# Two-block sequence kernel: the token difference ahead of the first mixes is taken by GpSimd instead of VectorE

**Profile.** How to read it: one execution, slowest core, us unless ns; L and a number is a source line. 1 busy time by engine, 2 the same in 40 slices (tenths; PEclk the granted TensorE clock), 3 DMA queues, 4 the chain that set the end, 5 groups by cost and what they waited for, 6 DMA issues and landing times.

```text
span 1043.9 us, 11765 instructions
## 1 busy us (share of the span) xinstructions
PE 983.6 (94%) x3298; PEld 500.9 (48%) x3298; DVE 653.6 (63%) x1318; ACT 496.6 (48%) x825; POOL 109.1 (10%) x91
## 2 busy tenths in 40 slices
PE   6999999999999999989999987899999998699998
PEld 2466656665666566654444453333333333334343
DVE  2566566566665566645343357899999998345553
ACT  3433243433334234413444436888888888552211
POOL 1000000000000000000000002233333423300000
PEclk8999999999999999989999978999999999979999
DMA  9400000000000000000000000000000000000000
GB/s 286 177 1 1 1 1 1 1 1 1 0 0 0 0 1 1 1 1 1 0 0 0 0 1 1 1 0 1 0 1 0 1 1 1 0 1 11 10 10 11
DMA packets 3536, 13.68 MB, mean 13 GB/s; under 512 B 784, under 2 KB 1040, under 8 KB 2880
## 3 DMA queue, kind: packets, MB, share of 16 engines
q1 hardware_dynamic: 3488, 13.10, 3.7%
HBM read 12.05 MB, written 1.05 MB: 13 GB/s over the span
## 4 chain that ended last, share of the span: by engine, by line
PE 74%; DVE 11%; issue 7%; ACT 5%; DMA 1%; POOL 1%; SPq 1%; DVEq 0%; ACTq 0%; POOLq 0%
PE bank L356 10%; PE bank L364 6%; PE bank L479 5%; PE bank L489 5%; PE bank L348 5%; PE bank L698 3%; PE bank L682 3%; PE bank L686 3%; PE bank L396 3%; PE bank L337 3%; PE bank L366 2%; PE bank L379 2%; PE bank L378 2%; PE bank L376 2%; PE bank L598 2%
## 5 line engine op out<-in xcount | busy, mean ns | idle before, releaser
L797 ACT ACTIVATE feat<-bank 128x512 f32<-128x512 f32 x128 | 75.7, 596 | 180.3 <-PE bank L356 180.1
L356 PE MATMUL bank<-stack,wfeat 128*128 128x512 f32 x256 | 127.5, 603 | 0.6 <-DVE stack L1283 0.6
L1289 DVE TENSOR_TENSOR scores<-bank,consts 128x384 f32<-128x384 f32 x128 | 71.1, 555 | 55.9 <-PE bank L366 53.3
L1383 DVE TENSOR_TENSOR hh<-bank,hr 128x512 f32<-128x512 f32 x64 | 44.2, 691 | 76.0 <-ACT hr L831 76.0
L364 PE MATMUL bank<-feat 128*128 128x256 f32 x256 | 83.8, 409 | 5.6 <-DVE scores L1289 5.6
L788 ACT ACTIVATE stack<-bank 64x512 f32<-64x512 f32 x64 | 37.8, 590 | 93.4 <-PE bank L348 93.4
L831 ACT ACTIVATE hr<-bank 128x512 f32<-128x512 f32 x64 | 38.1, 596 | 78.3 <-PE bank L479 78.3
L598 PE MATMUL bank<-wk,wrwkv 128*128 128x512 f32 x128 | 63.0, 615 | 11.7 <-DVE wk L1547 10.1
L364 PEld LDWEIGHTS bank<-feat 128*128 128x128 f32 x256 | 40.4, 189 | 58.7 <-issue 38.1
L479 PE MATMUL bank<-nrm,wmoe 128*128 (+1 forms) x128 | 67.0, 606 | 0.0
L489 PE MATMUL bank<-hh,wmoe 128*128 128x512 f32 x128 | 64.1, 591 | 0.0
(11 more groups left out here) (193 smaller groups left out, 1886.7 us busy)
## 6 DMA issues: line engine op xcount, KB each, us to landing
wrwkv<-in_wrwkv_dram SPq DMA_DIRECT2D x1, 3328.0 KB, 25.4
wgu<-in_wgu_dram SPq DMA_DIRECT2D x1, 1152.0 KB, 28.0
x<-in_x_dram SPq DMA_DIRECT2D x4, 256.0 KB, 3.8
wmoe<-in_keys_dram SPq DMA_DIRECT2D x1, 1024.0 KB, 16.0
wmoe<-in_vals_dram SPq DMA_DIRECT2D x1, 1024.0 KB, 17.9
out_dram<-x SPq DMA_DIRECT2D x4, 256.0 KB, 2.2
self<-in_sel_dram SPq DMA_DIRECT2D x1, 768.0 KB, 14.4
wdn<-in_wdn_dram SPq DMA_DIRECT2D x1, 576.0 KB, 28.9
```

The source lines that it names most:

```text
L356: pe.matmul(bank[FEAT[f % 2]][:, :], wfeat[:, h, :], stack[:, s, h, :], start=True, stop=True).then_inc(S["feat_done"], 1)
L797: act.activation(feat[:, p % 2, (f // 2) % 2, f % 2, :], bank[FEAT[f % 2]][:, :], ACT.Exp).then_inc(S["feat_exp"], 1)
L1289: dve.tensor_tensor(scores[:, i, :], bank[SC][:, 0:3 * P], causal, ALU.mult).then_inc(S["masked"], 1)
```

**Starting point.**

- median of 3 runs: 1043.09 us (1041.81 to 1045.33)
- the profiled execution: 1045.68 us, span 1043.9 us
- busy over the span: PE 94%, DVE 63%, ACT 48%, POOL 10%
- the stretch 690 to 880 us (recurrent stage): PE 178.42, DVE 177.12, ACT 162.63, POOL 65.17 us busy
- granted TensorE clock in that stretch: 1.00

**Reference program.**

```python
for l in range(L):                                   # L = 4
    h = layernorm(x, ln1_w[l], ln1_b[l])
    hh = time_shift(h)                               # the past token
    xk = h * tmk[l] + hh * (1 - tmk[l])
    xv = h * tmv[l] + hh * (1 - tmv[l])
    xr = h * tmr[l] + hh * (1 - tmr[l])
    k, v = xk @ Wk[l].T, xv @ Wv[l].T
    sr = sigmoid(xr @ Wr[l].T)
    x = x + (sr * wkv(time_decay[l], time_first[l], k, v)) @ Wo[l].T   # wkv: a scan over tokens
    h = layernorm(x, ln2_w[l], ln2_b[l])
    hh = time_shift(h)
    xk = h * cmk[l] + hh * (1 - cmk[l])
    xr = h * cmr[l] + hh * (1 - cmr[l])
    x = x + sigmoid(xr @ Wcr[l].T) * (square(relu(xk @ Wck[l].T)) @ Wcv[l].T)
```

**Modification.**

`shift1` is moved from VectorE's program to the end of the step in GpSimd's program, behind `state_num`. The function does the same subtraction on the same tiles. As another engine now reads `h1`, VectorE waits for the difference of the item before ahead of overwriting `h1` (in `norm1`, and ahead of the pad column at the start of a layer), and GpSimd waits for the three mixes of the item before ahead of overwriting `dif1`.

```diff
@@ GpSimd
+            def shift1(n):
+                pool.wait_ge(S["normed1"], n + 1)
+                pool.wait_ge(S["pad1_set"], n // NG + 1)
+                if n >= 1:
+                    pool.wait_ge(S["mixed1"], 3 * n)
+                pool.tensor_tensor(seqs(dif1), h1[:, :, 1:T1], h1[:, :, 0:T], ALU.subtract).then_inc(S["diff1"], 1)
...
                 do(shift2, s - 2)
                 do(state_den, s - 1)
                 do(state_num, s - 1)
+                do(shift1, s)
@@ VectorE
             def norm1(n):
                 l = n // NG
                 if n % NG == 0:
+                    if n >= 1:
+                        dve.wait_ge(S["diff1"], n)
                     pad(h1, l, LNB, "pad1_set")
                 dve.wait_ge(S["rstd1"], n + 1)
+                if n >= 1:
+                    dve.wait_ge(S["diff1"], n)
                 dve.scalar_tensor_tensor(out=h1[:, :, 1:T1], in0=seqs(bank[0][:, :]), scalar=vec[:, l, LNW:LNW + 1],
                                          in1=seqs(rs1), op0=ALU.mult, op1=ALU.mult).then_inc(S["normed1"], 1)
-
-            def shift1(n):
-                dve.wait_ge(S["normed1"], n + 1)
-                dve.wait_ge(S["pad1_set"], n // NG + 1)
-                dve.tensor_tensor(seqs(dif1), h1[:, :, 1:T1], h1[:, :, 0:T], ALU.subtract).then_inc(S["diff1"], 1)
...
                 do(norm1, s)
-                do(shift1, s)
                 do(receive, s - 1)
                 do(mix1, s, 0)
                 do(mix1, s, 1)
```

**Forecast.** A 16.7 us recurrent step was taken as bound by a cross-engine chain: receive, output product, residual sum, second norm. Losses of 9 x 0.43 + 3 x 0.7 = 6 us led to 1048.8 us, range 1043.5 to 1052 us.

**After the run.** Change in run time: +0.77%.

| | before | after |
|---|---|---|
| median of 6 runs | 1042.36 us (1041.45 to 1045.33) | 1051.7 us (1046.05 to 1053.38) |
| ratio after to before | | 1.0077, 95% interval 1.0049 to 1.0105 |
| the profiled execution, its span | 1045.68 us, 1043.9 us | 1053.03 us, 1051.2 us |
| busy over the span | DVE 653.6, POOL 109.1 us | DVE 650.8, POOL 122.1 us |

The change makes the kernel slower, by 0.77% or 8.0 us (0.0077 x 1043 us; 5.1 to 11.0 us by the interval). The two medians alone lie 9.3 us apart, which is inside that interval.

The account below looks back on a forecast made before the run.

Parts of the forecast that it names:

- taking the difference off VectorE gains nothing: Recurrent step: receive waits 0.53 us after the difference (0.80 us) for ScalarE's reciprocal, so nothing on the chain starts earlier.
- VectorE and GpSimd take turns, and a waiting operation gets its turn between two of the other engine: Operations reading SBUF alone: the engines alternate; receive takes 0.68 us at its shortest, 1.15 us beside GpSimd's last sum.
- either order of the last sum and receive costs the same: Before the residual sum: the last sum delays receive or the first mix; either way the chain loses 0.4 to 0.45 us.
- The strongest way to the other side: VectorE keeps its turn through receive and mixes; receive ends 0.47 us earlier in 12 steps, about 1038 us; faster: chance 0.12.
- the loss per step, and the number of steps: Recurrent stage: 0.4 to 0.45 us lost per step with the last sum, 12 such steps, three of them at 0.7 us.
- The prediction's sum: Whole recurrent stage: 9 steps at 0.43 us plus 3 at a layer's start at 0.7 us, 6 us lost.
- The last sum was taken at 1.04 us: GpSimd after the change: difference until about 700.78 us, then the last sum until about 701.82; such an operation alone takes 1.04.
- the working that gave 0.41 us: State sum ends at 699.74 us, then difference and last sum; receive ends near 702.38 in place of 701.97, 0.41 us later.
- At a layer's start the loss was estimated at 0.7 us: Three steps at a layer's start, where the difference must wait for a late norm: 0.7 us lost in each.
- The last sum was counted in 12 steps: Recurrent stage: 12 steps contain GpSimd's last sum, and each of them loses time.
- a step without the last sum loses nothing: Recurrent steps in which GpSimd's last sum doesn't run should lose nothing.

**Why the prediction was right, and where its sum fell short.**

**The main cause.** After the change the kernel took 1051.7 us against 1042.36, ratio 1.0077. The loss is time in which VectorE waits for GpSimd to be done with SBUF. The operation that releases the output product, `receive` on VectorE, needs ScalarE's reciprocal; ahead of the residual sum there also run, on GpSimd, the state sum (`state_num`) and the last sum (`add_ffn`). Moved to GpSimd, the difference (1.04 us there) delays GpSimd's last sum, which then starts 0.12 us before receive. The order is the one of before (difference, last sum, receive), but the difference's turn on SBUF is longer: it ends 1.00 us after the state sum on GpSimd, and ended 0.54 us after it on VectorE. Counted from the end of the state sum, receive ends 2.77 us later in place of 2.23, and takes 1.69 us in place of 1.15. A steady step of the recurrent stage (from one second norm to the next, no layer's start between) takes 17.26 us in place of 16.71, a step at a layer's start 17.84 in place of 16.86, and 13 steps together 8.40 us more. With the last sum left out of both kernels receive takes 0.69 us on a steady step in both, and that step is 16.37 us in both: the slower difference alone costs nothing there, as it is done before ScalarE releases receive; it costs only together with the last sum. With the difference cut to 2 columns, and every wait and signal kept, the steady step is 16.41 us: the crossing between the engines isn't what costs there. At a layer's start it has a share: with 2 columns the step is 17.20 us, still 0.34 us above the 16.86 before, as the last sum is queued on GpSimd behind the difference, and the difference waits for a late norm.

**That taking the difference off VectorE gains nothing: right.** The prediction said that nothing on the chain of waits would start earlier. Receive waits for ScalarE's reciprocal. VectorE's idle time ahead of it grew from 0.53 to 1.37 us. VectorE was nearly full (177 of 190 us busy in a stretch of the stage), but this piece of it was not on the chain.

**That VectorE and GpSimd take turns, and a waiting operation gets its turn between two of the other engine: right.** Receive ended 0.55 us after the last sum in the step shown, as it had ended 0.56 us after it before. An operation of VectorE with one input in PSUM wasn't held up: the first norm took 0.75 us (from 696.16 us) while the state sum ran (695.56 to 697.20). The Trainium skill, page "SBUF — State Buffer", section "Who interferes with whom", says that a VectorE instruction with two SBUF inputs contends with a GpSimd instruction that reads SBUF, and calls the port pair that the two share "an exclusive lock". The trace agrees: receive, with two SBUF inputs, took 0.69 us without the last sum on GpSimd and 1.69 us with it, and ended 0.55 us after that sum.

**That either order of the last sum and receive costs the same: borne out on steady steps.** I said that the chain loses 0.4 to 0.45 us whether the sum stands in front of receive or in front of the first mix. In the steady steps it stood in front of receive. With the order on GpSimd turned round, the last sum ahead of the difference, receive went through at 0.70 us and the first mix was held instead, by the difference; the steady step was 17.28 us, against 17.26. Receive's own duration is no measure of the step. At a layer's start the order on GpSimd did count, 17.29 us against 17.84: there the difference waits for a late norm, and with the sum behind it the sum waits too.

**The strongest way to the other side did not come.** It wanted VectorE to keep its turn through receive and both mixes, with the last sum after them, and gave 1038 us. But the last sum started 0.12 us ahead of receive, and at a layer's start it was served between receive and the mixes, having been queued first (681.11 us against 681.62).

**The step that was mis-sized: the loss per step, and the number of steps.** The prediction's sum gave 9 x 0.43 + 3 x 0.7 = 6.0 us; the traces give 10 x 0.545 + 3 x 0.98 = 8.4 us. Three terms make up the 2.4 us:

- The last sum was taken at 1.04 us, the duration of another GpSimd operation of the same shape. It takes 1.26 us, and a row of the kernel before, where no VectorE operation is ahead of it, said so (timeline, before):

```profile
893.91 1.26 POOL L1113 TENSOR_TENSOR rs<-wmoe,rs 128x512 f32<-128x512 f32 x1
```

  From the end of the state sum the difference and the last sum took 2.22 us (699.42 - 697.20) and not 2.08: 0.14 us more than the working that gave 0.41 us. The sum used 0.43, and 0.545 was measured, so 0.115 us a step were missing, about 1.0 us over 9 steps. The Trainium skill, page "Perfetto Trace Analysis", section "GPSIMD Engine Instruction", advises to time GpSimd by the spacing from start to start. So read, the difference is 1.00 us (697.16 to 698.16) and the last sum 1.21 us (893.91 to the next GpSimd start at 895.12), about the same gap as between the durations.
- At a layer's start the loss was estimated at 0.7 us and measured as 0.98 (17.84 against 16.86 us): the late difference holds receive, and the last sum then holds the mixes, both in one step. That is 0.8 us over three layers.
- The last sum was counted in 12 steps. It comes at the top of GpSimd's step s, which in time is the tail of step s-1, and so it meets 13 steps: 0.55 us more. That a step without the last sum loses nothing was right: the one from item 0 to item 1 took 19.08 us against 19.07.

The median of 1051.7 us lies 2.9 us above the predicted 1048.8 and only 0.3 us within the range of 1043.5 to 1052. (The sum of 6.0 us on the 1043.09 us measured first gives 1049.1; no term accounts for the 0.3 us between that and 1048.8.) The direction and the mechanism were right, the size too small by a quarter of the 8.0 us.

**What to carry to other kernels.**

Before an operation is moved from VectorE to GpSimd, ask what else is in GpSimd's queue behind it: two-input operations on SBUF were served one by one across both engines here, so the move took no turn away. It made the moved one longer (from the end of the state sum 1.00 us in place of 0.54), and what was queued behind it on GpSimd kept VectorE waiting for longer. Sum the turns of both engines between the two ends of the chain (here from the state sum to the residual sum), not the duration of one operation; on a steady step the order made no difference here (17.26 and 17.28 us), the number and length of turns did (16.37 us with one less). Where the moved operation must wait for a late input, put it behind what is ready: at a layer's start that order gave 17.29 us in place of 17.84. And take each GpSimd operation's own duration from a row where it runs alone: two of one shape took 1.04 and 1.26 us.

**What the runs showed of the hardware that was not expected.**

- Two GpSimd operations of the same form (tensor_tensor, 128x512, f32, SBUF alone) differ by a fifth: the difference 1.04 us, the last sum 1.26 to 1.28 us. The first reads one tile twice and writes another, the second adds in place; which of this makes the gap wasn't tried.
- The turns go by arrival in every case shown here. With the last sum ahead, receive (started 695.34 us) was served before the difference (695.44), although GpSimd had just finished one of its own operations.
- Not only two-input operations are held. The pad column of a layer's start, a VectorE operation on 2 columns with one tensor as its input, took 1.24 us while the state sum ran on GpSimd (in the kernel after the change from 678.14 us, the state sum from 677.71 to 679.35) and 0.16 us where GpSimd was idle (705.81 us).
- Dips of the granted clock fall on other steps in each execution (0.72 over 882 to 885 us after the change, 0.91 over 873 to 892 us with the difference cut to 2 columns, none there before), and lengthen the steps that they meet by 1.0 to 1.7 us. So a time can miss what a step shows: with the difference cut to 2 columns the steady step was 0.3 us shorter than before, and the ratio of the times 0.9997, with an interval of 0.9976 to 1.0018.
